# Storing both residual streams with the upper 64 channels one column right

## The chip, the cores and the metric

The program runs on all 8 cores of one Trainium2 chip. The cores do not talk to each other: each computes a stretch of the output tokens. Each core has TensorE (PE, with PEld for its weight loads), VectorE (DVE), ScalarE (ACT), GpSimd (POOL) and SyncE (SP), which run their own instruction lists and meet at semaphores. The metric is the device time in microseconds (us) of the slowest core. Everything is float32.

## The reference, cut to what matters

The input is x of 2048 tokens by 128 channels. A first attention with one softmax over the whole score matrix is added to x. Then a stack of six layers runs on the layer-normed result, and its output is scaled and added:

```python
def shift_tokens(t):
    a, s = jnp.split(t, 2, -1)
    s = jnp.pad(s, ((0, 0), (1, 0), (0, 0)))[:, :-1]
    return jnp.concatenate([a, s], -1)
for i in range(DEPTH):          # 6
    x = attn_layer(shift_tokens(x), Wqkv[i], q_scale[i], k_scale[i], Wo[i]) + x
    x = ffn_layer(shift_tokens(x), ln_g[i], ln_b[i], W1[i], b1[i], W2[i], b2[i]) + x
```

`shift_tokens` leaves channels 0 to 63 alone and takes channels 64 to 127 from the token before. `attn_layer` has 16 heads of 64, normed and rotated queries and keys, and attention in windows of 32 tokens that also see the window before. `ffn_layer` is a layer norm, a projection to 2 x 341, a gated GELU and a projection back to 128. Both branches read the shifted stream, and both are added to the stream as it is, unshifted.

## The kernel before, in words

Each core holds a stream of 512 tokens, four tiles of 128. Up to about 119 us it does the first attention; from then on it runs the six layers. The work of the layers is a list of 20 entries e = (layer, tile), 4 tiles in the first two layers and 3 in the others. All engines loop over the same step number n, and in step n they work on several entries: TensorE projects entry n, does scores and probabilities of entry n - 1, and output and feed-forward of entry n - 2. The order within a step is written out by hand at the end of each engine's block; nothing else schedules.

The residual streams lie channel by partition: `xa` is the stream at a layer's start, `xb` the one between attention and feed-forward. Channels are the 128 partitions, tokens the columns. ScalarE makes the shifted operand: `shifted_input(e)` (lines 777 and 778) copies 160 columns of partitions 0 to 63 of `xa`, and the same columns less one of partitions 64 to 127, into `xs[e % 2]`; `ffn_input(e)` (lines 846 and 847) does so with 128 columns of `xb` into `xs2`. TensorE reads `xs` in `projected` (line 519) and in `windows`, and `xs2` in `ffn_tokens`; its transposes are all recorded at line 368.

The order that matters here, from the middle of a step on:

- VectorE: `rotary_queries` (L1055, L1056), `masked_scores` (L1114), row maxima and sums, `inverse_sums` (L1130, L1131), then `attention_residual(n-2)` (L1138, which writes `xb`), `key_norms` and `query_norms` (L1080, L1073), `ffn_statistics` (L1148), `inverse_norms` (L1094, then the eight small instructions L920 to L927 of `rsqrt`), `ffn_normalised` (L1156), `normed_keys` (L1106), `hidden_gated` (L1167).
- Then the step n + 1 begins: `ffn_residual` (L1177, which writes `xa`), in the last layer `result` (L1191), `masked_scores` again.
- GpSimd: after the second L1131 it does `probabilities` (L1285), one `keys_rotated` (L1264) and two `queries_rotated` (L1258), each a 128x512 instruction.
- TensorE: after L1156 and L1106 it does a transpose, `keys_by_channel`, `gate` and `up` (L626), `queries_by_channel`, `down` (L646), `scores` (L569), `keys_by_channel`, `queries` (L519).
- ScalarE: `shifted_input(n)` stands between `values_kept(n-2, 0)` (L838) and `queries_kept(n-1, 0)` (L819); `ffn_input(n-3)` stands after `exponentials(n-2, 0)` (L826) and before `key_squares(n-1, 0)` (L790).

One tile of each layer (`EDGE_TILE`) holds the token before the sequence's start on core 0. There one column of partitions 64 to 127 is multiplied with a flag, by the small instructions L1142 on `xb` and L1183 on `xa`, each behind a wait for the instruction before it.

`need(engine, name, e)` (L266) is a wait until the named semaphore has counted entry e. Waits that do not fit into the instruction itself appear as EVENT_SEMAPHORE on the engine's queue.

Of the kernel before, what the change touches and what calls it, by code (L numbers as in the profile page):

```python
# [106 lines left out]
def program(nc, x, xo, wq, bq, wk, bk, wv, bv, wqkv, qs, ks, wo, lng, lnb, w1, b1, w2, b2, c, wmod,  # L107
# [3 lines left out]
    with ctx:  # L111
# [16 lines left out]
        PAD = W + 1  # L128
        xa = sb("xa", PAD + OWN)
        xb = sb("xb", 1 + OWN)  # L130
# [57 lines left out]
        xs = [buf(P + W), buf(P + W)]  # L188
# [8 lines left out]
        xs2, xn2, xnT = buf(P), buf(P), buf(P)  # L197
# [56 lines left out]
        names = "t_xw t_x2 t_xn t_hg t_ha t_w2 a_xs a_xw a_xs2 a_xnT a_gel v_xb v_rs v_lnx v_h v_xa g_tab".split()  # L254
# [25 lines left out]
        def tile_in(e):  # L280

            l, t = TILES[e]
            return TILES.index((l - 1, t)) if l else -1

# [79 lines left out]
        def _(pe):  # L364
# [150 lines left out]
            def projected(e, part, h, o):  # L515

                pe.wait_ge(s_wqk, 16 * (layer(e) + 1))
                w = 2048 * slot(e) + 1024 * part + 512 * h
                return mm(o, xs[e % 2][:, W:], wqk[:, w:w + 512], start=True, stop=True)  # L519

            def queries(e, h):
                if live(e):
                    need(pe, "a_xs", e)
                    need(pe, *(("a_sqq0", e - 1), ("a_QT0", e - 1))[h])
                    projected(e, 0, h, pq[h]).then_inc(S["t_pq%d" % h], 1)

            def keys(e, h):
                if live(e):
                    need(pe, "a_xs", e)
                    need(pe, *(("a_sqq1", e), ("a_KT0", e - 1))[h])  # L530
                    projected(e, 1, h, pk[h]).then_inc(S["t_pk%d" % h], 1)

            def windows(e):

                if live(e):
                    need(pe, "a_xs", e)
                    need(pe, "v_xa", e - 3)
                    for par in range(2):
                        last = tr(xwp[:, P * par:P * par + P], xs[e % 2][:, W * par:W * par + P])
                    last.then_inc(S["t_xw"], 1)  # L540
# [113 lines left out]
            pe.wait_ge(a_xa, 1)  # L654
# [3 lines left out]
            pe.wait_ge(a_xa, 2)  # L658
# [32 lines left out]
        def _(act):  # L691
# [70 lines left out]
            def before_layers(n, a, b):  # L762

                act.wait_ge(t_x2T, n)
                A(xa[:, PAD + P * a:PAD + P * b], b6[:, 0:P * (b - a)], ACT.Identity, scale=cb1, bias=modT[:, 3:4])\
                    .then_inc(a_xa, 1)

            def shifted_input(e):

                if live(e):  # L770
                    if layer(e) == 0:
                        act.wait_ge(*((v_edge, 1) if tile(e) else (a_xa, 1)))
                    need(act, "v_xa", tile_in(e))
                    for name in ("t_pq0", "t_pq1", "t_pk0", "t_pk1", "t_xw"):
                        need(act, name, e - 2)
                    o = tile(e) * P + (PAD - W)
                    A(xs[e % 2][0:64, :], xa[0:64, o:o + P + W], ACT.Copy)
                    A(xs[e % 2][64:128, :], xa[64:128, o - 1:o - 1 + P + W], ACT.Copy).then_inc(S["a_xs"], 1)
# [61 lines left out]
            def ffn_input(e):  # L840

                if live(e):
                    need(act, "v_xb", e)
                    need(act, "t_x2", e - 1)
# [29 lines left out]
            shifted_input(0)  # L874
            before_layers(2, 1, OT)
            for n in range(0, E + 3):
                query_squares(n - 1, 1)
                if live(n - 2):
                    table_of(ACT.Exp)
                exponentials(n - 2, 0)  # L880
                ffn_input(n - 3)
# [12 lines left out]
                if n > 0:  # L894
                    shifted_input(n)
# [10 lines left out]
        def _(dve):  # L906
# [226 lines left out]
            def attention_residual(e):  # L1133
                if live(e):
                    need(dve, "t_out1", e)
                    need(dve, "a_xs2", e - 1)
                    o = tile(e) * P
                    V.tensor_tensor(xb[:, o + 1:o + 1 + P], op, xa[:, PAD + o:PAD + o + P], ALU.add)\  # L1138
                        .then_inc(S["v_xb"] if tile(e) != EDGE_TILE else v_edge, 1)
                    if tile(e) == EDGE_TILE:  # L1140
                        dve.wait_ge(v_edge, 1 + 2 * layer(e) + 1)
                        V.tensor_scalar(xb[64:128, EDGE:EDGE + 1], xb[64:128, EDGE:EDGE + 1], flag[64:128, :], None,  # L1142
                                        ALU.mult).then_inc(S["v_xb"], 1)
# [28 lines left out]
            def ffn_residual(e):  # L1172
                if live(e):
                    need(dve, "t_w2", e)
                    need(dve, "a_xs", e + 1)
                    o = tile(e) * P
                    V.scalar_tensor_tensor(out=xa[:, PAD + o:PAD + o + P], in0=w2p,  # L1177
                                           scalar=b2T[:, layer(e):layer(e) + 1], in1=xb[:, o + 1:o + 1 + P],
                                           op0=ALU.add, op1=ALU.add)\
                        .then_inc(S["v_xa"] if tile(e) != EDGE_TILE else v_edge, 1)  # L1180
                    if tile(e) == EDGE_TILE:
                        dve.wait_ge(v_edge, 1 + 2 * layer(e) + 2)
                        V.tensor_scalar(xa[64:128, PAD + EDGE - 1:PAD + EDGE], xa[64:128, PAD + EDGE - 1:PAD + EDGE],  # L1183
                                        flag[64:128, :], None, ALU.mult).then_inc(S["v_xa"], 1)

            def result(e):

                if live(e) and layer(e) == L - 1:
                    need(dve, "v_xa", e)
                    o = tile(e) * P  # L1190
                    V.scalar_tensor_tensor(out=x1[:, o:o + P], in0=xa[:, PAD + o:PAD + o + P], scalar=gbf,  # L1191
                                           in1=x1[:, o:o + P], op0=ALU.mult, op1=ALU.add).then_inc(v_fin, 1)
# [5 lines left out]
            dve.wait_ge(a_xa, 2)  # L1198
            V.tensor_scalar(xa[64:128, PAD + EDGE - 1:PAD + EDGE], xa[64:128, PAD + EDGE - 1:PAD + EDGE],
                            flag[64:128, :], None, ALU.mult).then_inc(v_edge, 1)  # L1200
# [29 lines left out]
        def _(pool):  # L1230
# [8 lines left out]
            G.memset(xa[:, 0:PAD], 0.0)  # L1239
# [102 lines left out]
```

## Time and profile before

| what | value |
|---|---|
| time, median of 3 runs | 625.29 us (625.14 to 626.85) |
| profiled execution: span of the slowest core (core 0) | 623.1 us |
| spans of the eight cores | 617.6 to 623.1 us |
| PE busy | 514.7 us (83%) |
| PEld busy | 387.4 us (62%) |
| DVE busy | 451.6 us (72%), 1048 instructions |
| ACT busy | 390.8 us (63%), 742 instructions |
| POOL busy | 254.3 us (41%), 231 instructions |

The span runs from the first to the last instruction of the slowest core in one profiled execution; the time of the runs is 2.2 us above it. Busy is the time in which the engine executes, as a share of the span. No engine is busy all the time: the step is a chain that passes from one engine to the next.

### The profile page before, as it was taken

To read this page: it belongs to the slowest core of one execution; us is meant where nothing else is said; L and a number is where in the kernel's file an instruction comes from. 1 tells how busy PE (TensorE), PEld (TensorE's weight loads), DVE (VectorE), ACT (ScalarE), POOL (GpSimd) and SP (SyncE) were. 2 spreads that over 40 slices of the span, in tenths; PEclk is the share of its full clock that TensorE was granted. 3 is DMA by queue.
4 is the path that set the end of the run, shared out by engine and by line. 5 is a ranking of instruction groups with operands and counts; after the bars stand their busy time and mean duration, and the time that the engine had idled before them with its cause. 6 is when DMAs were issued, how large, how long until landed. Compare 5 with 4: busy or idle time off the path is not lost.

```text
span 623.1 us, 11148 instructions; the slowest of 8 cores (617.6 to 623.1 us)
## 1 busy us (share of the span) xinstructions
PE 514.7 (83%) x3710; PEld 387.4 (62%) x3710; DVE 451.6 (72%) x1048; ACT 390.8 (63%) x742; POOL 254.3 (41%) x231
## 2 busy tenths in 40 slices
PE   3999999655978988989889779779779779779674
PEld 3566665233766876777677567567667667567663
DVE  6565464579769768778778789788788798788642
ACT  2556774145666667757658658668667668667641
POOL 5000000055455355465374474474473464463410
PEclk9999999769778778778779889899789799899896
DMA  6905443000002000101000120003000100000000
GB/s 179 231 9 129 96 143 108 0 0 1 11 2 68 2 2 0 44 2 57 13 1 2 38 72 3 2 0 75 37 1 2 35 2 2 1 2 2 1 1 13
DMA packets 22243, 21.58 MB, mean 35 GB/s; under 512 B 7470, under 2 KB 19372, under 8 KB 21292
## 3 DMA queue, kind: packets, MB, share of 16 engines
q1 hardware_dynamic: 21756, 20.41, 12.2%
q8 instruction: 31, 0.51, 0.3%
q10 hardware_dynamic: 432, 0.46, 0.3%
q14 instruction: 24, 0.20, 0.1%
HBM read 20.67 MB, written 0.20 MB: 33 GB/s over the span
## 4 chain that ended last, share of the span: by engine, by line
PE 51%; DVE 35%; issue 10%; ACT 2%; DMA 1%; DVEq 1%; POOL 0%; SPq 0%; ACTq 0%
PE ps L368 11%; PE ps L626 8%; PE ps L519 7%; PE ps L569 5%; PE ps L467 5%; PE ps L605 5%; DVE arena L1106 4%; DVE small L1080 4%; PE ps L451 3%; DVE small L920 3%; DVE small L1094 3%; DVE small L1130 3%; PE ps L646 3%; DVE arena L1056 2%; PE ps L481 2%
## 5 line engine op out<-in xcount | busy, mean ns | idle before, releaser
L368 PE MATMUL ps<-ident,arena 128*128 128x128 f32 x620 | 113.8, 325 | 84.1 <-DVE arena L1156 44.9
L368 PEld LDWEIGHTS ps<-ident,arena 128*128 128x128 f32 x620 | 86.4, 165 | 121.4 <-DVE arena L1156 53.2
L1278 POOL TENSOR_TENSOR arena<-arena,small 128x512 f32<-128x512 f32 x40 | 41.8, 1046 | 163.9 <-DVE small L1123 163.9
L519 PE MATMUL ps<-wqk,arena 128*128 128x512 f32 x160 | 91.9, 670 | 6.4 <-issue 4.5
L605 PEld LDWEIGHTS ps<-arena,wvo 128*128 128x128 f32 x640 | 78.9, 202 | 9.4 <-issue 9.3
L605 PE MATMUL ps<-arena,wvo 128*128 128x128 f32 x640 | 79.2, 286 | 0.0
L1271 POOL TENSOR_TENSOR arena<-arena,small 128x512 f32<-128x512 f32 x40 | 50.0, 1270 | 35.6 <-DVE small L927 35.6
L819 ACT ACTIVATE QTz<-ps 64x512 f32<-64x512 f32 x80 | 47.3, 591 | 20.7 <-PE ps L368 19.8
L1250 POOL TENSOR_TENSOR arena<-tabb,scl 128x256 f32<-128x256 f32 x20 | 14.6, 732 | 109.1 <-PE ps L368 109.1
L1264 POOL TENSOR_TENSOR arena<-arena 128x512 f32<-128x512 f32 x40 | 50.8, 1269 | 15.7 <-DVE arena L1066 15.7
L569 PEld LDWEIGHTS ps<-KT,QTz 128*64 128x64 f32 x1280 | 43.5, 145 | 21.8 <-issue 17.8
L626 PE MATMUL ps<-arena,w1b 128*128 128x128 f32 (+1 forms) x240 | 51.0, 396 | 1.4 <-ACT arena L854 1.4
L1167 DVE SCALAR_TENSOR_TENSOR arena<-ps,b1c,arena 128x128 f32<-128x128 f32 (+1 forms) x60 | 17.3, 344 | 46.6 <-PE ps L626 43.5
L569 PE MATMUL ps<-KT,QTz 128*64 128x64 f32 x1280 | 48.8, 233 | 2.4 <-issue 1.6
L1258 POOL TENSOR_TENSOR arena<-arena 128x512 f32<-128x512 f32 x40 | 49.8, 1267 | 0.0
L1285 POOL TENSOR_TENSOR arena<-arena,small 128x512 f32<-128x512 f32 x40 | 41.8, 1046 | 17.3 <-DVE small L1131 17.3
L626 PEld LDWEIGHTS ps<-arena,w1b 128*128 128x128 f32 (+1 forms) x240 | 47.5, 286 | 1.7 <-issue 1.7
L590 PE MATMUL ps<-arena 64*128 64x256 f32 x320 | 42.8, 409 | 4.0 <-ACT arena L832 3.7
L1106 DVE TENSOR_TENSOR arena<-arena,small 128x512 f32<-128x512 f32 x40 | 39.3, 983 | 4.1 <-POOL arena L1264 4.1
L519 PEld LDWEIGHTS ps<-wqk,arena 128*128 128x128 f32 x160 | 26.4, 204 | 25.6 <-issue 22.6
L808 ACT ACTIVATE KT<-ps 128x512 f32<-128x512 f32 x40 | 23.9, 597 | 27.9 <-PE ps L368 26.1
L838 ACT ACTIVATE arena<-ps 128x1024 f32<-128x1024 f32 x40 | 40.8, 1019 | 0.5
(129 smaller groups left out, 969.7 us busy)
## 6 DMA issues: line engine op xcount, KB each, us to landing
wqk<-in_L_ffn_Wqkv SPq DMA_DIRECT2D x6, 1024.0 KB, 5.9
arena<-in_L_ffn_Wqkv SPq DMA_DIRECT2D x4, 512.0 KB, 6.0
arena<-in_L_ffn_Wo SPq DMA_DIRECT2D x8, 256.0 KB, 7.2
w1b<-in_L_ffn_W SPq DMA_DIRECT2D x6, 341.0 KB, 3.1
arena<-const_own_mask SPq DMA_DIRECT2D x1, 1216.0 KB, 12.1
arena<-in_L_attn_x SPq DMA_DIRECT2D x4, 256.0 KB, 7.2
tabb<-in_L_ffn_Wqkv SPq DMA_DIRECT2D x2, 512.0 KB, 5.4
wqk<-in_L_ffn_Wo SPq DMA_DIRECT2D x4, 256.0 KB, 6.9
```

The costliest lines, as they stand in the source:

```text
L368: return nc.tensor.transpose(o, i, ident[0:n, 0:n])
L519: return mm(o, xs[e % 2][:, W:], wqk[:, w:w + 512], start=True, stop=True)
L569: last = mm(sc[h][64 * (w % 2):64 * (w % 2) + 64, o:o + 64], Qz[:, p, w, :], K3[:, p, W * w:W * w + NK], start=True, stop=True)
L590: last = mm(yp[h][:, o:o + 256].rearrange("p (a m) -> p a m", a=PR // 2), xw[e % 2][rows, P * par:P * par + P], half_of(pT, e, h)[rows, :] ...
L605: last = mm(op.rearrange("p (w q) -> p w q", w=4), wvo[:, o:o + P], y4[:, :, j // 2, j % 2, :], start=(h == 0 and j == 0), stop=(h == 1 an ...
L626: last = mm(o[0:kn, P * j:P * j + P], w1b[:, w:w + kn], xnT, start=True, stop=True)
L819: last = A(Qz[DH * r:DH * r + DH, :, :, r, :], q4[DH * r:DH * r + DH], ACT.Copy)
L1106: V.tensor_tensor(k_, k_, rk[e % 2][:, 16 + 8 * h:24 + 8 * h][:, :, None] .broadcast_to([P, H // 2, DH]), ALU.mult).then_inc(S["v_kn%d" % ...
L1258: G.tensor_tensor(q_, q_, half_of(qsn, 0, h), ALU.add).then_inc(S["g_qr%d" % h], 1)
L1264: G.tensor_tensor(k_, k_, half_of(ksn, 0, h), ALU.add).then_inc(S["g_kr%d" % h], 1)
L1271: G.tensor_tensor(q_, q_, rk[e % 2][:, 8 * h:8 * h + 8][:, :, None].broadcast_to([P, H // 2, DH]), ALU.mult).then_inc(S["g_qn%d" % h], 1)
L1278: G.tensor_tensor(s_, s_, smax[:, 8 * h:8 * h + 8][:, :, None].broadcast_to([P, H // 2, NK]), ALU.subtract).then_inc(S["g_sub%d" % h], 1)
```

## The change

Partitions 64 to 127 of both streams are stored one column to the right. A plain slice of 128 columns (`shifted`) is then the shifted input, and TensorE reads it from `xa` and `xb` directly. The two functions `shifted_input` and `ffn_input` with their four ScalarE copies per step go, and with them `xs`, `xs2` and their semaphores. What needs the stream unshifted (`unshifted`) now reads or writes two slices of 64 partitions, so one instruction becomes two: in `attention_residual`, `ffn_residual`, `result` and `before_layers`.

```diff
+        def shifted(x, t, n=0):
+            a = x.shape[1] - OWN - 1 + t * P
+            return x[:, a - n:a + P]
+
+        def unshifted(x, t):
+            a = x.shape[1] - OWN - 1 + t * P
+            return x[0:64, a:a + P], x[64:128, a + 1:a + 1 + P]
...
-                return mm(o, xs[e % 2][:, W:], wqk[:, w:w + 512], start=True, stop=True)
+                return mm(o, shifted(xa, tile(e)), wqk[:, w:w + 512], start=True, stop=True)
+
+            def layer_input(e):
+                if layer(e):
+                    need(pe, "v_xa", tile_in(e))
+                else:
+                    pe.wait_ge(*((v_edge, 1) if tile(e) else (a_xa, 2)))
...
             def ffn_tokens(e):
                 if live(e):
-                    need(pe, "a_xs2", e)
                     need(pe, "v_xb", e)
-                    tr(x2p, xs2).then_inc(S["t_x2"], 1)
+                    tr(x2p, shifted(xb, tile(e))).then_inc(S["t_x2"], 1)
...
-            pe.wait_ge(a_xa, 1)
             for t in REST:
                 last = tr(b6[:, P * (t - 1):P * t], x2n[:, t, :])
             last.then_inc(t_x2T, 1)
-            pe.wait_ge(a_xa, 2)
...
             def before_layers(n, a, b):
                 act.wait_ge(t_x2T, n)
-                A(xa[:, PAD + P * a:PAD + P * b], b6[:, 0:P * (b - a)], ACT.Identity, scale=cb1, bias=modT[:, 3:4])\
-                    .then_inc(a_xa, 1)
-
-            def shifted_input(e):
...
-                    A(xs[e % 2][0:64, :], xa[0:64, o:o + P + W], ACT.Copy)
-                    A(xs[e % 2][64:128, :], xa[64:128, o - 1:o - 1 + P + W], ACT.Copy).then_inc(S["a_xs"], 1)
+                for k0, k1 in ((0, 64), (64, 128)):
+                    o = W + P * a + k0 // 64
+                    A(xa[k0:k1, o:o + P * (b - a)], b6[k0:k1, 0:P * (b - a)], ACT.Identity,
+                      scale=cb1[k0:k1, :], bias=modT[k0:k1, 3:4]).then_inc(a_xa, 1)
...
-            def ffn_input(e):
...
-                    A(xs2[0:64, :], xb[0:64, o + 1:o + 1 + P], ACT.Copy)
-                    A(xs2[64:128, :], xb[64:128, o:o + P], ACT.Copy).then_inc(S["a_xs2"], 1)
...
             def attention_residual(e):
                 if live(e):
                     need(dve, "t_out1", e)
-                    need(dve, "a_xs2", e - 1)
-                    o = tile(e) * P
-                    V.tensor_tensor(xb[:, o + 1:o + 1 + P], op, xa[:, PAD + o:PAD + o + P], ALU.add)\
-                        .then_inc(S["v_xb"] if tile(e) != EDGE_TILE else v_edge, 1)
+                    need(dve, "t_x2", e - 1)
+                    for k0, x_, y_ in zip((0, 64), unshifted(xa, tile(e)), unshifted(xb, tile(e))):
+                        last = V.tensor_tensor(y_, op[k0:k0 + 64, :], x_, ALU.add)
+                    last.then_inc(S["v_xb"] if tile(e) != EDGE_TILE else v_edge, 1)
...
             def ffn_residual(e):
                 if live(e):
                     need(dve, "t_w2", e)
-                    need(dve, "a_xs", e + 1)
...
+                    for name in ("t_pq0", "t_pq1", "t_pk0", "t_pk1", "t_xw"):
+                        need(dve, name, e + 1)
+                    for k0, x_, y_ in zip((0, 64), unshifted(xb, tile(e)), unshifted(xa, tile(e))):
+                        last = V.scalar_tensor_tensor(out=y_, in0=w2p[k0:k0 + 64, :],
+                                                      scalar=b2T[k0:k0 + 64, layer(e):layer(e) + 1], in1=x_,
+                                                      op0=ALU.add, op1=ALU.add)
+                    last.then_inc(S["v_xa"] if tile(e) != EDGE_TILE else v_edge, 1)
...
+                    for k0, x_ in zip((0, 64), unshifted(xa, tile(e))):
+                        last = V.scalar_tensor_tensor(out=x1[k0:k0 + 64, o:o + P], in0=x_, scalar=gbf[k0:k0 + 64, :],
+                                                      in1=x1[k0:k0 + 64, o:o + P], op0=ALU.mult, op1=ALU.add)
+                    last.then_inc(v_fin, 1)
```

In `queries`, `keys` and `windows` the wait for `a_xs` becomes `layer_input(e)`: a wait for the `ffn_residual` that wrote this tile in the layer before, which is three entries back from the third layer on and four entries back in the second.

## Rows read from the trace of the kernel before

**Rows 1.** The chain that ended last, shares of the span by engine (the page's part 4).
```profile
PE 51%; DVE 35%; issue 10%; ACT 2%; DMA 1%; DVEq 1%; POOL 0%; SPq 0%; ACTq 0%
```
**Rows 2.** Waits from 200 to 600 us: who waited for whom, us in total, times, longest.
```profile
PEld ps L368 <- DVE arena L1156: 47.1, 18, 3.1
...
ACT arena L846 <- DVE xb L1138: 19.0, 12, 2.2
...
DVE arena L1114 <- PE ps L569: 14.2, 18, 1.9
...
PEld ps L368 <- ACT arena L847: 2.7, 6, 1.0
...
DVE small L1148 <- PE ps L368: 2.0, 5, 1.1
```
**Rows 3.** Timeline, 440 to 450 us, VectorE, ScalarE, weight loads: start, duration, [idle before].
```profile
446.45 0.35 DVE L1177 SCALAR_TENSOR_TENSOR xa<-ps,small,xb 128x128 f32<-128x128 f32 x1 [0.95 <-PE ps L646]
...
447.54 0.69 DVE L1114 TENSOR_TENSOR arena<-ps,maskb 128x512 f32<-128x512 f32 x1 [0.49 <-PE ps L569]
...
447.43 0.33 ACT L778 ACTIVATE arena<-xa 64x160 f32<-64x160 f32 x1
...
447.82 0.30 PEld L519 LDWEIGHTS ps<-wqk,arena 128*128 128x128 f32 x2
```
**Rows 4.** Timeline, a usual step, VectorE and GpSimd, 456 to 462 us.
```profile
456.01 0.20 DVE L1131 RECIPROCAL small<-small 128x8 f32<-128x8 f32 x1
456.13 0.25 DVE L1138 TENSOR_TENSOR xb<-ps,xa 128x128 f32<-128x128 f32 x1
456.30 0.68 DVE L1080 TENSOR_REDUCE small<-arena 128x8 f32<-128x512 f32 x1
...
458.92 0.91 DVE L1094 TENSOR_SCALAR small<-small 128x32 f32<-128x32 f32 x1
459.87 1.19 DVE L920 TENSOR_SCALAR small<-small 128x33 int32<-128x33 int32 x1
...
458.52 2.49 POOL L1258 TENSOR_TENSOR arena<-arena 128x512 f32<-128x512 f32 x2
```
**Rows 5.** The same of a step with the edge tile, 434 to 438 us.
```profile
434.46 2.50 POOL L1258 TENSOR_TENSOR arena<-arena 128x512 f32<-128x512 f32 x2
...
435.24 0.55 DVE L1094 TENSOR_SCALAR small<-small 128x32 f32<-128x32 f32 x1
435.82 1.19 DVE L920 TENSOR_SCALAR small<-small 128x33 int32<-128x33 int32 x1
```
**Rows 6.** The same of a step at a lower TensorE clock, 244 to 248 us.
```profile
244.49 2.49 POOL L1258 TENSOR_TENSOR arena<-arena 128x512 f32<-128x512 f32 x2
...
246.01 1.01 DVE L1094 TENSOR_SCALAR small<-small 128x32 f32<-128x32 f32 x1
```
**Rows 7.** The chain of waits, 458 us: the queue's own wait ahead of L1094.
```profile
458.82 0.05 DVEq L266
```
**Rows 8.** Timeline, start of the layers, 118 to 124 us.
```profile
118.57 0.46 ACT L765 ACTIVATE xa<-ps,small 128x128 f32<-128x128 f32 x1 [6.87 <-PE ps L368]
...
119.84 3.75 PE L519 MATMUL ps<-wqk,arena 128*128 128x512 f32 x4 [1.39 <-issue]
```
**Rows 9.** Timeline, last two steps, 608 to 621 us.
```profile
608.20 0.29 DVE L1138 TENSOR_TENSOR xb<-ps,xa 128x128 f32<-128x128 f32 x1 [2.96 <-PE ps L605]
608.53 0.31 ACT L846 ACTIVATE arena<-xb 64x128 f32<-64x128 f32 x1 [5.04 <-DVE xb L1138]
...
609.21 0.33 PE L368 MATMUL ps<-ident,arena 128*128 128x128 f32 x1 [1.04 <-ACT arena L847]
...
619.21 0.35 DVE L1177 SCALAR_TENSOR_TENSOR xa<-ps,small,xb 128x128 f32<-128x128 f32 x1 [1.80 <-PE ps L646]
...
619.48 0.60 DVE L1191 SCALAR_TENSOR_TENSOR x<-xa,small,x 128x128 f32<-128x128 f32 x2
```
**Rows 10.** Busy time by stretch, core 0: PE, PEld, DVE, ACT, POOL, granted clock, DMA.
```profile
190.00:318.00 128.00, 115.29 (x878) 92.92 (x878) 99.21 (x218) 86.08 (x166) 66.57 (x60) 0.77 0.07 23
318.00:590.00 272.00, 222.86 (x1909) 177.93 (x1909) 220.03 (x470) 189.16 (x360) 140.17 (x126) 0.91 0.06 16
```

More of the change, by code:

```diff
@@ L127, in program @@
         wvo = sb("wvo", L * H * P)
-        PAD = W + 1
-        xa = sb("xa", PAD + OWN)
-        xb = sb("xb", 1 + OWN)
+        xa = sb("xa", W + OWN + 1)
+        xb = sb("xb", OWN + 1)
         x1 = sb("x1", OWN)
@@ L187, in program @@
         off = [0]
-        xs = [buf(P + W), buf(P + W)]
         xw = [buf(2 * P), buf(2 * P)]
@@ L196, in program @@
         ysb = [buf(2048) for _ in range(2)]
-        xs2, xn2, xnT = buf(P), buf(P), buf(P)
+        xn2, xnT = buf(P), buf(P)
         gel, hid = buf(3 * P), buf(3 * P)
@@ L252, in program @@
         v_fin, t_fin, a_fin = sem("v_fin"), sem("t_fin"), sem("a_fin")
-        names = "t_xw t_x2 t_xn t_hg t_ha t_w2 a_xs a_xw a_xs2 a_xnT a_gel v_xb v_rs v_lnx v_h v_xa g_tab".split()
+        names = "t_xw t_x2 t_xn t_hg t_ha t_w2 a_xw a_xnT a_gel v_xb v_rs v_lnx v_h v_xa g_tab".split()
         halved = ("t_pq t_pk t_sc t_trk t_trq t_pT t_y t_out a_sqq a_sqk a_ex a_kcar a_KT a_QT a_pT a_y "
@@ L283, in tile_in, with edge_token @@
             return TILES.index((l - 1, t)) if l else -1
+        def shifted(x, t, n=0):
[4 more added lines that the diff above has]
+            return x[0:64, a:a + P], x[64:128, a + 1:a + 1 + P]
+        def edge_token(x):
+            a = x.shape[1] - OWN + EDGE - 1
+            return x[64:128, a:a + 1]
         @block.sync
@@ L518, in projected @@
                 w = 2048 * slot(e) + 1024 * part + 512 * h
-                return mm(o, xs[e % 2][:, W:], wqk[:, w:w + 512], start=True, stop=True)
+                return mm(o, shifted(xa, tile(e)), wqk[:, w:w + 512], start=True, stop=True)
[4 more added lines that the diff above has]
+                    pe.wait_ge(*((v_edge, 1) if tile(e) else (a_xa, 2)))
             def queries(e, h):
                 if live(e):
-                    need(pe, "a_xs", e)
+                    layer_input(e)
                     need(pe, *(("a_sqq0", e - 1), ("a_QT0", e - 1))[h])
@@ L528, in keys @@
                 if live(e):
-                    need(pe, "a_xs", e)
+                    layer_input(e)
                     need(pe, *(("a_sqq1", e), ("a_KT0", e - 1))[h])
@@ L535, in windows @@
                 if live(e):
-                    need(pe, "a_xs", e)
+                    layer_input(e)
                     need(pe, "v_xa", e - 3)
+                    x_ = shifted(xa, tile(e), W)
                     for par in range(2):
-                        last = tr(xwp[:, P * par:P * par + P], xs[e % 2][:, W * par:W * par + P])
+                        last = tr(xwp[:, P * par:P * par + P], x_[:, W * par:W * par + P])
                     last.then_inc(S["t_xw"], 1)
@@ L873, in _ @@
             before_layers(1, 0, 1)
-            shifted_input(0)
             before_layers(2, 1, OT)
@@ L893, in _ @@
                 values_kept(n - 2, 0)
-                if n > 0:
-                    shifted_input(n)
                 queries_kept(n - 1, 0)
@@ L1197, in _ @@
             rotary_queries(0, 0)
[L1198 to L1200 removed]
+            dve.wait_ge(a_xa, 4)
+            V.tensor_scalar(edge_token(xa), edge_token(xa), flag[64:128, :], None, ALU.mult).then_inc(v_edge, 1)
             for n in range(0, E + 3):
@@ L1238, in _ @@
                 G.memset(k_[:, :], 0.0)
-            G.memset(xa[:, 0:PAD], 0.0)
+            G.memset(xa[:, 0:W + 1], 0.0)
             G.memset(xb[:, :], 0.0).then_inc(g_init, 1)
```

27 lines of the change are left out of this document (4 added, 23 removed).

## The prediction

> **What bounds the kernel now.** I read the chain of waits first, by engine: TensorE and VectorE hold 86% of it, ScalarE 2% [rows 1]. An engine with 2% of the chain gives little when 80 of its instructions go. The waits come next. What concerns the four copies is there, but mostly as ScalarE waiting for VectorE (19.0 us ahead of L846), not as somebody waiting for ScalarE: TensorE's loads wait 2.7 us in 6 steps for L847, and in the same steps they wait 47.1 us in all, 2.6 us each time, for VectorE's L1156 a little later [rows 2]. What TensorE gains ahead of `ffn_tokens` it therefore loses at L1156. VectorE waits for `ffn_tokens` (L1148) only 2.0 us in 5 cases, of which the longest is 1.1, in the last steps; the other four are (2.0 - 1.1) / 4 = 0.23 each [rows 2].
>
> Then the timelines. The period of a step closes so: `queries` on TensorE, VectorE without a gap from L1055 to L1131, then GpSimd, then VectorE's rsqrt to L1106, then TensorE to the next `queries`. The reader is to see the third link. L1094 (128x32) takes 0.91 and L920 (128x33) 1.19, though their neighbours of that size take 0.2. L920 ends at 459.87 + 1.19 = 461.06, and the pair of L1258 on GpSimd ends at 458.52 + 2.49 = 461.01 [rows 4]. In the edge step they end at 437.01 and 436.96 [rows 5], 0.05 apart again. There L1142 has made VectorE later: L1094 starts 0.78 after the pair instead of 0.40, and is 0.36 shorter (0.55 for 0.91). So VectorE stands still until GpSimd is done, and GpSimd was released by the second L1131, which is ahead of `attention_residual`.
>
> **The change, part by part.** Terms are made against the profiled span of 623.1 us; the median of the runs is 2.2 us above it, and I carry these 2.2 unchanged.
>
> The xa copies (two of 0.33 per step): `queries` loads its weights at 447.82, after TensorE's own work, and L778 ends at 447.43 + 0.33 = 447.76 [rows 3]. They are hidden, by 0.06 us only, and nothing is gained behind them, since TensorE has no gap there. Worth 0 in the steady steps.
>
> The xb copies (two of 0.31 per step), with ScalarE's wait for L1138 ahead of them: 0, covered by the 2.6 us that TensorE waits at L1156. `key_squares` and `probs_kept` come up to 0.6 us earlier and meet that same wait.
>
> The second half of `attention_residual`: L1080 starts 0.17 after L1138 [rows 4], so a further one costs 0.17 if instructions of 64 and 128 partitions cost the same; the full 0.25 is the upper end, 0 the lower. It lies in the time that L1094 is held. The cover is 0.40 of L1094's 0.91 or more; in the edge step L1094 may start until the first L1258 ends, at 434.46 + 1.25 = 435.71, and starts at 435.24: cover 0.47 [rows 5]. In the steps at the lower clock it starts at 246.01, is held by the second L1258 and ends at 247.02 for 246.98 [rows 6]: covered too. So 0. With the cover gone it would be 0.17 in 14 steps (20 less the four with 0.23 of wait and the last two): +2.4 us.
> The Trainium skill, "SBUF — State Buffer", section "Who interferes with whom", calls the shared port pair of VectorE and GpSimd an exclusive lock that is held for the whole instruction, so the loser fully blocks; rows 4 and 5 agree, with 0.05 us between the ends. By it the term is 0, and without it the +2.4. It also says that a VectorE instruction with at most one SBUF input, outside the two-port modes, doesn't contend; both new halves of the residuals read one operand from PSUM, so by it they aren't held themselves.
>
> The second half of `ffn_residual`: L1191 follows L1177 by 0.27 [rows 9], so +0.27, between 0 and 0.35. Its waits grow from two to six, of which four stand behind the one that comes last (`t_w2`). A wait in VectorE's queue took 0.05 [rows 7], so +0.20; the lower end is 0 (already counted, or held by the instruction), the upper end 0.15 each if they don't overlap, 0.60. Queued behind is `masked_scores` (L1114), which waits for TensorE's scores anyway: 0.49 in the edge step [rows 3], 14.2 / 18 = 0.79 on the average [rows 2]. 0.27 + 0.20 = 0.47 is just under 0.49. So 0. TensorE's `queries` now wait for `xa`: 446.45 + 0.20 + 0.27 + 0.35 = 447.27, or some 447.5 with the edge instruction, before 447.82 [rows 3]: 0.
>
> Start of the layers: L765 becomes two and the two copies behind it go, ahead of the first `queries`, which stood waiting 1.39 [rows 8]: -0.66 + 0.31 (a ScalarE instruction of 64x128, row of L846 in rows 9) = -0.35; bounds -0.66 and -0.20 (if the half costs L765's 0.46). VectorE's first L1055 waits for these matmuls, so it comes through.
>
> Last entry, `attention_residual` to the transpose, with nothing beside it: now 609.21 - 608.20 = 1.01. After: 0.17 + 0.29 + 0.05 for the semaphore = 0.51, so -0.50 (bounds -0.36 and -0.67) [rows 9].
>
> End: L1177 and two L1191 in a row before the last transpose, each of them now two. 3 x 0.27 = +0.81, and the four waits +0.20 (bounds 0 and 1.65) [rows 9].
>
> Sum: 0 - 0.35 - 0.50 + 0.81 + 0.20 = +0.16. Span 623.3, time 625.5 us.
>
> **The rivals.**
> (A) ScalarE is on the path where the profile shows no wait. `shifted_input` stands ahead of `queries_kept` and `keys_kept`, and `scores` of the first half of the heads need both. If the matmuls between are shorter than shown (their ends are modelled), TensorE follows ScalarE by up to 0.66 a step. For it: the margin of 0.06. Against: VectorE's L1055 to L1131 has no gap that earlier scores could fill, and ScalarE's share of the chain is 2%. If a third of the 0.66 came through in 20 steps: -4.4, 621 us.
> (B) Slower: `ffn_residual` takes the place of the scores as what L1114 waits for. Place: the start of each step on VectorE, the new half and the four waits. It decides from 0.49 us of added time in the six edge steps and 0.79 in the rest. With 0.15 a wait it is 0.87: 6 x 0.38 + 14 x 0.08 = +3.4, 628.9 us. For it: I am 0.02 below the edge. Against: 0.05 was seen.
> (C) TensorE's granted clock. It was 0.77 from 190 to 318 us and 0.91 from 318 to 590 on core 0 [rows 10]; a recorded matmul took 115.29 / 878 = 0.131 and 222.86 / 1909 = 0.117 us, a ratio of 1.12. Some 8 us of a step of 23.5 are TensorE's alone, so a step at the lower level is about 1 us longer (estimate). If two steps more or fewer are spent there, the time moves by 2 us either way, with no cause in the change: 623.4 or 627.5.
> (D) The halves cost more than their pitch and the cover of the GpSimd lock fails at the edge: +2.4 us from above, 627.9. Against: rows 4 and 5.
>
> **How the numbers follow.** Forecast 0.66; (A) 0.07; (B) 0.09; (C) 0.07 on each side; (D) 0.04. What can be told from no change is 0.3%, or 1.9 us: 623.4 to 627.2. The forecast lies inside it with nearly all its weight; (A) and the fast half of (C) are faster; (B), (D) and the slow half of (C) slower, with a part of (B) and (C) inside. That makes 0.13 faster, 0.69 same, 0.18 slower. The range takes in both halves of (C), (D), and most of the way to (B): 622.8 to 628.2.
>
> **What would show it.** Right: the ends of L920 and of the second L1258 still within 0.05 us, L1094 shorter by some 0.17 in the usual step, and VectorE with some 43 instructions more but a step as long as before; ScalarE's wait ahead of L790 in place of that ahead of L846, and 78 instructions fewer there. TensorE's wait for L1156 is as large as before or larger. (B) shows as the idle time ahead of L1114 going to nothing, (A) as steps shorter by 0.2 or more with `scores` earlier after `queries`, (C) as a granted clock of the middle stretch away from 0.77 and 0.91. The forecast is wrong if the steps from 345 to 580 us are longer or shorter by over 0.1 us each at the same clock.

## The result, and the profile after

The changed kernel takes 630.02 us (median of 4 runs, 628.57 to 631.20), the kernel before 625.21 in the same comparison (median of 4 runs, 622.73 to 626.85). The ratio is 1.0097, with a 95% interval from 1.0071 to 1.0122: the change made the kernel about 1% slower. The forecast was 625.5, with a range to 628.2. Some executions of any of these kernels take 3 to 5% longer as a whole, with a lower granted clock on part of the cores: every ratio in this document leaves them out, while the medians are over all runs.

The page of the changed kernel, its span line, part 1 and the engine shares of part 4:

```profile
span 628.5 us, 11059 instructions; the slowest of 8 cores (623.4 to 628.5 us)
...
PE 519.7 (83%) x3710; PEld 393.6 (63%) x3710; DVE 459.9 (73%) x1091; ACT 366.6 (58%) x664; POOL 254.3 (40%) x231
...
PE 50%; DVE 35%; issue 10%; POOL 1%; DMA 1%; ACT 1%; DVEq 1%; POOLq 0%; SPq 0%; ACTq 0%
```

ScalarE has 78 instructions and 24 us of work fewer, VectorE 43 instructions and 8 us more: the counts follow from the diff. The chain looks as before [rows 1]. PE's busy time grew by 5.0 us with the very same 3710 instructions, and that is the first hint: the same work on TensorE took longer.

The first and the last L1149 (`ffn_normalised`, L1156 before) of 17 steps, in the timelines of the two kernels. The changed kernel:

```profile
176.63 0.41 DVE L1149 TENSOR_SCALAR arena<-ps,small 128x128 f32<-128x128 f32 x1
...
584.66 0.41 DVE L1149 TENSOR_SCALAR arena<-ps,small 128x128 f32<-128x128 f32 x1
```

The kernel before:

```profile
176.62 0.41 DVE L1156 TENSOR_SCALAR arena<-ps,small 128x128 f32<-128x128 f32 x1
...
579.83 0.41 DVE L1156 TENSOR_SCALAR arena<-ps,small 128x128 f32<-128x128 f32 x1
```

Up to here the two are level (176.63 and 176.62). The 17 steps take 408.03 us instead of 403.21, so +4.82. What follows the last of them adds 43.84 - 43.27 = +0.57. Together that is the 5.4 us between the spans. The loss is in the steps: +4.01 in the last ten of them, and +0.81 in the seven before, where one step of 25.05 us stands against one of 24.09.

Busy time by stretch, core 0 of the changed kernel (PE, PEld, DVE, ACT, POOL, granted clock, DMA):

```profile
190.00:318.00 128.00, 115.00 (x873) 93.25 (x872) 101.11 (x227) 78.64 (x143) 65.59 (x59) 0.76 0.08 23
318.00:590.00 272.00, 225.58 (x1867) 181.16 (x1866) 220.38 (x487) 171.53 (x309) 140.55 (x126) 0.85 0.05 16
```

In the first stretch the granted clock is as before (0.76 for 0.77). In the second it is 0.85 where it was 0.91 [rows 10], and not on core 0 alone: it is 0.85 on all eight cores of the changed kernel and 0.90 to 0.92 on the eight of the kernel before.

The last ten of the steps took 23.81 to 23.90 us each; before, they lay between 22.20 and 24.05, with a mean of 23.47. The same view, cut at the starts of L1156 and L1149, gives the clock of single steps. Three steps of the kernel before, then one of the changed kernel:

```profile
510.67:532.87 22.20, 17.60 (x166) 13.68 (x166) 19.34 (x41) 16.41 (x31) 12.28 (x11) 1.00 0.01 2
532.87:556.29 23.42, 19.16 (x166) 15.22 (x166) 19.11 (x40) 16.30 (x31) 12.27 (x11) 0.93 0.00 1
486.67:510.67 24.00, 20.18 (x166) 16.16 (x166) 19.09 (x42) 16.30 (x31) 12.28 (x11) 0.86 0.08 23
...
536.86:560.76 23.90, 19.95 (x166) 15.98 (x166) 19.38 (x43) 15.05 (x27) 12.27 (x11) 0.86 0.00 1
```

The length of a step goes with its clock. Of the ten steps before, one had 1.00 (22.20 us), six had 0.93 (23.12 to 23.54) and three had 0.86 (23.98 to 24.05). In the changed kernel all ten have 0.86. Set against a step of the same clock, a changed step is even 0.1 to 0.2 us shorter: what it lost is the steps with 1.00 and 0.93.

Now the place in the step. Waits from 200 to 600 us, changed kernel (who waited for whom, us in total, times, longest):

```profile
PEld ps L380 <- DVE arena L1149: 51.8, 17, 3.7
...
DVE arena L1107 <- PE ps L588: 7.0, 14, 1.8
```

Timeline of a step of the changed kernel, 458 to 466 us:

```profile
458.53 0.20 DVE L1124 RECIPROCAL small<-small 128x8 f32<-128x8 f32 x1
458.65 0.55 DVE L1131 TENSOR_TENSOR xb<-ps,xa 64x128 f32<-64x128 f32 x2
...
459.23 0.69 DVE L1073 TENSOR_REDUCE small<-arena 128x8 f32<-128x512 f32 x1
...
459.45 0.59 ACT L838 ACTIVATE arena<-ps 128x512 f32<-128x512 f32 x1
...
460.50 2.09 PE L609 MATMUL ps<-arena 64*128 64x256 f32 x16
...
461.04 2.49 POOL L1253 TENSOR_TENSOR arena<-arena 128x512 f32<-128x512 f32 x2
...
461.98 0.37 DVE L1087 TENSOR_SCALAR small<-small 128x32 f32<-128x32 f32 x1
462.39 1.18 DVE L913 TENSOR_SCALAR small<-small 128x33 int32<-128x33 int32 x1
...
465.20 0.41 DVE L1149 TENSOR_SCALAR arena<-ps,small 128x128 f32<-128x128 f32 x1
...
465.67 0.47 PE L380 MATMUL ps<-ident,arena 128*128 128x128 f32 x1 [3.08 <-DVE arena L1149]
```

And the same ScalarE row and TensorE rows of the kernel before, in the step whose VectorE rows are [rows 4]:

```profile
457.57 1.15 ACT L832 ACTIVATE arena<-ps 128x512 f32<-128x512 f32 x2
...
458.42 2.00 PE L590 MATMUL ps<-arena 64*128 64x256 f32 x16 [0.33 <-ACT arena L832]
...
463.15 0.47 PE L368 MATMUL ps<-ident,arena 128*128 128x128 f32 x1 [2.74 <-DVE arena L1156]
```

Count both from the second reciprocal (L1131 before, 456.01 in [rows 4]; L1124 after, 458.53). L1149 comes 6.67 us behind it, before it was 462.69 - 456.01 = 6.68: VectorE and GpSimd are not slower. But TensorE's products with the values (L609, L590 before) start 1.97 us behind it instead of 2.41. ScalarE, which hands the transposed probabilities on (L838, L832 before), starts that 0.92 us behind the reciprocal instead of 1.56, since it no longer stands behind the two copies of `xb`. TensorE is done 0.4 us earlier and then idles for 3.08 us instead of 2.74.

What the clock does in that idle stretch and behind it, changed kernel, 441 to 444 us (granted clock is the third number from the end):

```profile
441.00:442.00 1.00, 0.20 (x1) 0.18 (x1) 0.93 (x4) 0.00 (x0) 0.63 (x1) 0.62 0.00 0
442.00:443.00 1.00, 0.27 (x1) 0.00 (x0) 1.00 (x2) 0.69 (x2) 1.00 (x2) 0.50 0.00 0
443.00:444.00 1.00, 0.98 (x5) 0.98 (x6) 1.00 (x2) 0.05 (x1) 0.86 (x1) 0.50 0.00 0
```

It falls to 0.50 (the 1.2 GHz level) by the end of the idle stretch. The transposes and `gate` and `up`, which are the step's TensorE part of the chain, start at half speed:

```profile
443.02 1.12 PE L380 MATMUL ps<-ident,arena 128*128 128x128 f32 x4 [0.75 <-DVE arena L1099]
443.93 2.77 PE L644 MATMUL ps<-arena,w1b 128*128 128x128 f32 x12
```

At the upper level these take 0.66 and 1.49 us, as the rows of the sixteen fillers below show. The kernel before isn't free of it: nine of its last ten steps have the lower level too, but most of them for a shorter time, so that their mean is 0.93 and not 0.86.

### The profile page after: what moved, and what is told of

It is laid out like the page before. It is cut to its first block, busy times and chain, and to the rows that moved or that the text cites. A ratio compares the mean times of both kernels' runs of the same rounds, so it can differ in the third digit from the quotient of the medians.

```text
span 628.5 us, 11059 instructions; the slowest of 8 cores (623.4 to 628.5 us)
## 1 busy us (share of the span) xinstructions
PE 519.7 (83%) x3710; PEld 393.6 (63%) x3710; DVE 459.9 (73%) x1091; ACT 366.6 (58%) x664; POOL 254.3 (40%) x231
## 4 chain that ended last, share of the span: by engine, by line
PE 50%; DVE 35%; issue 10%; POOL 1%; DMA 1%; ACT 1%; DVEq 1%; POOLq 0%; SPq 0%; ACTq 0%
PE ps L380 11%; PE ps L644 8%; PE ps L531 6%; PE ps L588 5%; PE ps L624 5%; PE ps L479 5%; DVE small L1073 4%; DVE arena L1099 4%; PE ps L463 3%; DVE small L913 3%; DVE small L1123 3%; PE ps L664 2%; DVE small L1066 2%; PE ps L493 2%; PE ps L512 2%
## 5 line engine op out<-in xcount | busy, mean ns | idle before, releaser
L380 PEld LDWEIGHTS ps<-ident,arena 128*128 128x128 f32 x560 | 84.4, 176 | 121.5 <-DVE arena L1149 58.7
L531 PE MATMUL ps<-wqk,xa 128*128 128x512 f32 x160 | 87.2, 650 | 5.6 <-issue 5.6
L644 PE MATMUL ps<-arena,w1b 128*128 128x128 f32 (+1 forms) x240 | 52.5, 405 | 1.8 <-ACT arena L851 1.8
L644 PEld LDWEIGHTS ps<-arena,w1b 128*128 128x128 f32 (+1 forms) x240 | 49.2, 295 | 2.1 <-issue 2.1
L1253 POOL TENSOR_TENSOR arena<-arena 128x512 f32<-128x512 f32 x40 | 49.9, 1268 | 0.0
L609 PE MATMUL ps<-arena 64*128 64x256 f32 x320 | 45.3, 425 | 0.0
L796 ACT ACTIVATE arena<-ps 128x512 f32<-128x512 f32 x40 | 23.5, 588 | 35.1 <-PE ps L531 35.1
```

The costliest lines, as they stand in the source:

```text
L380: return nc.tensor.transpose(o, i, ident[0:n, 0:n])
L531: return mm(o, shifted(xa, tile(e)), wqk[:, w:w + 512], start=True, stop=True)
L609: last = mm(yp[h][:, o:o + 256].rearrange("p (a m) -> p a m", a=PR // 2), xw[e % 2][rows, P * par:P * par + P], half_of(pT, e, h)[rows, :] ...
L644: last = mm(o[0:kn, P * j:P * j + P], w1b[:, w:w + kn], xnT, start=True, stop=True)
L1253: G.tensor_tensor(q_, q_, half_of(qsn, 0, h), ALU.add).then_inc(S["g_qr%d" % h], 1)
```

## The experiments

Three theories stood against each other. (1) The longer idle stretch brings the lower clock level into more steps. (2) The added VectorE instructions and waits cost the time. (3) TensorE reads its operands slower from the streams than from the copies. In each comparison the kernel before ran beside on the same chip; its medians were 625.74, 623.31 and 624.35 us in the three of them, so the ratios are what to compare.

**The two halves of the change, each alone.** Each half still needs both residuals as two instructions, since one of the streams that they read or write is stored in two slices; so the halves share the added VectorE instructions, and their ratios needn't multiply to that of the whole. The xb half:

```diff
-                    tr(x2p, xs2).then_inc(S["t_x2"], 1)
+                    tr(x2p, xb[:, tile(e) * P:tile(e) * P + P]).then_inc(S["t_x2"], 1)
...
-                ffn_input(n - 3)
```

> The xb half of the change alone (the xa copies stay). Theory 1, the clock: TensorE ends its probabilities-times-values work earlier because ScalarE no longer stands behind the xb copies, so its idle time ahead of L1149 (L1156 before) grows from 2.5 to 2.75 us to about 3.1, and each step then starts at TensorE's lower level; the steps of the last stretch become 23.9 us each, and the time is 629 to 631 us like the whole change. Theory 2, the added VectorE instructions and waits: the xb half has three of the four added instructions of a step, so half to three quarters of the 4.8 us, 627.5 to 629, with the idle time as before. Theory 3, TensorE reads its operand slower from the streams than from the copies: only one transpose of some 60 instructions reads xb, so 625 to 626.

Measured: 629.47 us, ratio 1.0063 (1.0042 to 1.0083), as theory 1 had it.

The xa half (`xb` as before, with its two copies):

```diff
-                return mm(o, xs[e % 2][:, W:], wqk[:, w:w + 512], start=True, stop=True)
+                return mm(o, shifted(xa, tile(e)), wqk[:, w:w + 512], start=True, stop=True)
...
-                if n > 0:
-                    shifted_input(n)
```

> The xa half of the change alone (the xb copies stay). Theory 1: ScalarE still holds back the relay of the probabilities behind the xb copies, the idle time stays at 2.5 to 2.75 us and the mixture of steps between 22.2 and 24.1 us stays: 624.5 to 626. Theory 2: the waits and the halves of ffn_residual are here, so 627 to 629. Theory 3: the projections (8 of the long matmuls of a step) read xa, so 629 to 631.

Measured: 618.74 us, ratio 0.9899 (0.9855 to 0.9943). The loss comes with the xb half, and the xa half is faster than the kernel before, which theory 1 hadn't expected (624.5 to 626). Theory 3 falls: the long matmuls read `xa` here. The waits of `ffn_residual` are here too.

Waits from 318 to 590 us and busy time of the same stretch, core 0. The xb half:

```profile
PE ps L372 <- DVE arena L1150: 35.4, 12, 3.0
...
318.00:590.00 272.00, 223.32 (x1855) 180.25 (x1856) 220.47 (x485) 178.39 (x329) 138.75 (x124) 0.87 0.05 16
```

The xa half:

```profile
PE ps L380 <- DVE arena L1161: 26.5, 12, 2.5
...
318.00:590.00 272.00, 219.96 (x1982) 177.33 (x1981) 224.58 (x501) 184.71 (x342) 140.37 (x126) 0.94 0.05 16
```

The idle stretch is 35.4 / 12 = 2.95 us in the one and 26.5 / 12 = 2.21 in the other, the granted clock 0.87 and 0.94. The kernel before has 2.57 and 0.91. The xa half is below the kernel before, and its idle stretch is the shorter one: the second instruction of `attention_residual` makes `xb` later, so the copies, and with them the probabilities and the products with the values, come later as well. In the step at 450 us of the xa half the products (L609) start at 451.45, 2.70 us behind the reciprocal at 448.75, where it was 2.41 before and 1.97 in the changed kernel. That these 0.3 us bring the whole gain is argued here and tried with the split residuals below.

**The xb copies put back, unread**, and as its control **the xa copies put back, unread**. To the changed kernel:

```diff
+            def copies_unused(e):
+                if live(e):
+                    need(act, "v_xb", e)
+                    o = tile(e) * P
+                    A(xs2[0:64, :], xb[0:64, o:o + P], ACT.Copy)
+                    A(xs2[64:128, :], xb[64:128, o + 1:o + 1 + P], ACT.Copy).then_inc(S["a_xs2"], 1)
...
                 exponentials(n - 2, 0)
+                copies_unused(n - 3)
                 key_squares(n - 1, 0)
...
+                    need(dve, "a_xs2", e - 1)
```

> The whole change, with the two ScalarE copies of xb put back in their old place in ScalarE's order; nobody reads what they write, TensorE reads the stream directly. Theory 1: the idle time ahead of L1149 goes back towards 2.7 us and the time to 624.5 to 626.5, although work was added. Theory 2 and theory 3: 630 us, as the changed kernel.

Measured: 620.06 us, ratio 0.9911 (0.9875 to 0.9946): the way that theory 1 said, and below its 624.5 to 626.5. `attention_residual` is split here as it is in the xa half, and `xb` and the products come as late (2.72 us behind the reciprocal).

The control has the same with 160 columns of `xa`, ahead of `queries_kept(n - 1, 0)`:

> The changed kernel with the two copies of xa put back in their old place in ScalarE's order, unread. It is the control for the copies of xb put back (620.1 us): as much ScalarE work, but in a place where TensorE has no idle stretch. Theory 1: the idle time ahead of L1149 stays at 3.1 us and the time at 629 to 632. If any added ScalarE work raised TensorE's clock, or if the steps need ScalarE to be slow in general, 620 to 622.

Measured: 630.12 us, ratio 1.0099 (1.0072 to 1.0126).

Two copies that nobody reads, put ahead of the probabilities, take some 10 us off; two larger ones elsewhere in ScalarE's order take nothing. It isn't the load on ScalarE, it is where TensorE's idle stretch begins. The same views, xb copies put back:

```profile
PE ps L380 <- DVE arena L1158: 28.8, 12, 2.4
...
318.00:590.00 272.00, 220.62 (x1972) 177.33 (x1974) 225.56 (x498) 182.23 (x341) 141.63 (x127) 0.94 0.05 16
```

xa copies put back:

```profile
PE ps L381 <- DVE arena L1161: 35.6, 12, 3.2
...
318.00:590.00 272.00, 222.29 (x1875) 180.46 (x1877) 220.64 (x485) 177.90 (x329) 137.97 (x123) 0.87 0.06 16
```

The first has 2.40 us of idle time and a clock of 0.94, the second 2.97 and 0.87. In the first, TensorE also waits 0.76 us a step ahead of its products (9.1 us in 12 steps), which with the 2.40 makes more than the 2.98 of the changed kernel: the idle time hasn't gone, it is broken up by 2 us of matmuls.

**The VectorE instructions alone**, in the kernel before, at the old columns, with all four copies. Both residuals split:

```diff
-                    V.tensor_tensor(xb[:, o + 1:o + 1 + P], op, xa[:, PAD + o:PAD + o + P], ALU.add)\
-                        .then_inc(S["v_xb"] if tile(e) != EDGE_TILE else v_edge, 1)
+                    for k0 in (0, 64):
+                        last = V.tensor_tensor(xb[k0:k0 + 64, o + 1:o + 1 + P], op[k0:k0 + 64, :],
+                                               xa[k0:k0 + 64, PAD + o:PAD + o + P], ALU.add)
+                    last.then_inc(S["v_xb"] if tile(e) != EDGE_TILE else v_edge, 1)
```

> The kernel before with nothing changed but attention_residual and ffn_residual, each as two instructions of 64 partitions, at the old columns; all four copies stay. Theory 2, the added VectorE instructions cost: 628 to 631 us. Theory 1, the clock: the xb copies now start 0.25 us later, so the relay of the probabilities and TensorE's products with the values end later, the idle time ahead of L1156 shrinks from 2.5 to 2.75 us to 2.2 to 2.5, as in the xa half alone, and the time comes to 617 to 621, although only work was added.

Measured: 622.75 us, ratio 0.9990 (0.9972 to 1.0007). The 628 to 631 of theory 2 didn't come, but the 617 to 621 of theory 1 didn't either, so this run alone doesn't separate a cost of the added instructions from a gain by the clock. The trace has the idle stretch that was expected (2.20 to 2.46 us), and something that eats a part of the gain. Timeline of core 4, 441 to 445 us, a step with the edge tile:

```profile
441.20 0.72 DVE L1180 SCALAR_TENSOR_TENSOR xa<-ps,small,xb 64x128 f32<-64x128 f32 x2 [0.49 <-PE ps L646]
...
442.20 0.34 ACT L777 ACTIVATE arena<-xa 64x160 f32<-64x160 f32 x1 [0.58 <-DVE xa L1187]
442.55 0.33 ACT L778 ACTIVATE arena<-xa 64x160 f32<-64x160 f32 x1
442.94 0.30 PEld L519 LDWEIGHTS ps<-wqk,arena 128*128 128x128 f32 x2 [0.34 <-ACT arena L778]
...
444.10 0.69 DVE L1055 TENSOR_TENSOR arena<-ps,arena 128x512 f32<-128x512 f32 x1 [0.40 <-PE ps L519]
```

Here is the wait for which the prediction had found a margin of 0.06 us: the split `ffn_residual` is later, the xa copies wait for it, `queries` waits for the copies, and VectorE for `queries`. The xa half of the change takes this relay away: it has the same two splits and is at 0.9899. The waits that the trace shows are small, though: from 318 to 590 us on core 0 VectorE waits 1.5 us for `queries` where it waited 0.5 before, so they explain about 1 us in twelve steps, and the rest of the difference stays open. What is left without the second split was tried with only `attention_residual` split:

> The kernel before with attention_residual alone as two instructions (ffn_residual whole, all four copies kept). Splitting both gave 622.75 us, as the kernel before, although the idle time ahead of L1156 fell to 2.2 to 2.46 us; its trace shows L777 and then queries late behind the split ffn_residual, VectorE's first L1055 of a step waiting 0.40 us. Theory 1: without that second split the steps keep the short idle time and lose the lateness: 617 to 620 us, as the xa half alone (618.7). Theory 2: half of the added instructions, no faster than 622.

Measured: 621.35 us, ratio 0.9946 (0.9925 to 0.9967): faster than the kernel before, as theory 1 says in sign, but less than the 617 to 620 expected. In its profile cores 0, 1, 6 and 7 span 620 to 622 us with a clock of 0.79 from 190 to 318 us, and cores 2 and 5 span 613 and 614 us, like those of the xa half, with 0.94 and 0.95 in that stretch. Between the two groups the difference is a third value of the clock, of which more below. But cores 3 and 4, without it, span 618 and 616 us, so it isn't the whole reason; why the time missed the size that theory 1 gave stays open.

**Work in the idle stretch.** Eight, then sixteen transposes of the identity, whose output is overwritten unread, in the changed kernel and in the kernel before:

```diff
+            def filler(e, k):
+                if live(e):
+                    need(pe, "a_xw", e + 2)
+                    for _ in range(k):
+                        tr(xnp, ident[:, :])
...
                 values(n - 1, 0)
+                filler(n - 2, 8)
                 normed_by_channel(n - 2)
```

> The changed kernel with eight transposes of the identity on TensorE per step, in the idle stretch between the products with the values and the wait for L1149; their output is overwritten unread. Theory 1: the stretch is broken, TensorE stays at its upper level into gate and up, the steps come down to 22.2 us or so (the shortest that either kernel shows), 20 steps x 1.2 to 1.7 = 24 to 34 us less, and even half of that is 618 us or less. Theory 2 and 3: 630 us or more, since only work is added.

Measured: 616.22 us, ratio 0.9856 (0.9819 to 0.9894). Clearly faster, and below the 618 that theory 1 had as its upper end, but the 22.2 us step came only one time in four (four steps in a row took 23.36, 23.12, 22.18 and 23.52), so the 24 to 34 us weren't reached.

> The kernel before with eight transposes of the identity per step in TensorE's idle stretch, output overwritten unread. Theory 1: idle time ahead of L1156 about 1.2 to 1.5 us, time as that of the changed kernel with the same filler, 615 to 618 us, so with the clock held alike the change itself is worth 0 +- 2. If the change has a cost of its own beside the clock (theory 2 or 3), this one is 3 us or more faster than the changed kernel with the filler.

Measured: 616.24 us, ratio 0.9893 (0.9872 to 0.9915). The changed kernel with eight had 0.9856 in another comparison, and the two intervals overlap.

> The changed kernel with sixteen such transposes per step. With eight, one step in four ran at the upper level throughout (22.2 us) and three did not (23.1 to 23.5), with 1.5 us idle before L1149. Theory 1: with 0.5 us or less idle there, all steps come to 22.2, 20 x 0.8 = 16 us less than with eight, 600 us. Against it: if the short idle time between L1149's transpose and the next (0.9 us) is enough to lower the clock, 610 to 616; if the sixteen delay the transpose after L1149, more.

Measured: 599.62, 600.16 and 602.55 us in three runs (a fourth took 630.27, and the median over the four is 601.36), ratio 0.9639 (0.9611 to 0.9667).

> The kernel before with sixteen. Theory 1: within 2 us of the changed kernel with sixteen, 600 us or so. Since here TensorE ends its products 0.4 us later, the sixteen may delay L1156's transpose by up to 0.3 us a step, then up to 6 us more than the changed kernel with sixteen.

Measured: 599.94 us, ratio 0.9629 (0.9613 to 0.9646).

This is the version that beats both kernels, by 4%, with 16 more useless matmuls a step. Busy time of the changed kernel with sixteen, core 0, and a step's end in its timeline (core 5):

```profile
318.00:590.00 272.00, 235.41 (x2188) 185.69 (x2186) 226.89 (x517) 175.99 (x317) 137.84 (x123) 1.00 0.06 16
...
442.41 1.97 PE L380 MATMUL ps<-ident 128*128 128x128 f32 x16 [0.46 <-ACT arena L810]
445.04 0.33 PE L380 MATMUL ps<-ident,arena 128*128 128x128 f32 x1 [0.66 <-DVE arena L1156]
446.26 0.66 PE L380 MATMUL ps<-ident,arena 128*128 128x128 f32 x4 [0.90 <-DVE arena L1106]
446.76 1.49 PE L644 MATMUL ps<-arena,w1b 128*128 128x128 f32 x12
```

The kernel before with sixteen, core 0:

```profile
318.00:590.00 272.00, 236.14 (x2187) 187.54 (x2186) 222.10 (x491) 191.69 (x364) 137.81 (x123) 1.00 0.05 16
```

The clock is 1.00 throughout (the 2.4 GHz level). The twelve matmuls of `gate` and `up` take 1.49 us, in the changed kernel they took 2.77. All steps are 22.16 to 22.23 us long in either kernel, but for one of 22.39 in the changed one. With the clock held, the change costs nothing in a step, with all of its VectorE instructions and its reads from the streams in place: this is the run that rules out theories 2 and 3.

The traces of the stretch from 318 to 590 us, core 0, side by side (idle time is the wait of PE for L1149 or its like, the total over its count; `time over before` is the ratio of the whole runs):

| kernel | idle stretch, us | granted clock | time over before |
|---|---|---|---|
| changed | 35.8 / 12 = 2.98 | 0.85 | 1.0097 |
| changed, xa copies back | 2.97 | 0.87 | 1.0099 |
| xb half | 2.95 | 0.87 | 1.0063 |
| before | 30.8 / 12 = 2.57 | 0.91 | 1 |
| changed, xb copies back | 2.40 | 0.94 | 0.9911 |
| `attention_residual` split | 28.5 / 12 = 2.38 | 0.92 | 0.9946 |
| both residuals split | 26.0 / 11 = 2.36 | 0.94 | 0.9990 |
| xa half | 2.21 | 0.94 | 0.9899 |
| changed, 8 fillers | 17.2 / 11 = 1.56 | 0.94 | 0.9856 |
| before, 8 fillers | 15.5 / 11 = 1.41 | 0.94 | 0.9893 |
| changed, 16 fillers | 8.9 / 12 = 0.74 | 1.00 | 0.9639 |
| before, 16 fillers | 7.3 / 12 = 0.61 | 1.00 | 0.9629 |

The clock goes with the idle stretch, in coarse steps and but for one row, while ScalarE's work goes up and down. The time follows the clock at both ends of the table; among the rows with 2.2 to 2.4 us it doesn't, since the split residuals alone gained less than their clock promises.

Two rows of the views that the table is made from, the kernel before and the changed one, from 318 to 590 us:

```profile
PE ps L368 <- DVE arena L1156: 30.8, 12, 2.7
...
PE ps L380 <- DVE arena L1149: 35.8, 12, 3.3
```

## Why the prediction was wrong

**The step that failed** is the one on the xb copies: "0, covered by the 2.6 us that TensorE waits at L1156". The cover is real: L1149 stands 6.67 us behind the reciprocal as it did. But I took an idle stretch on TensorE as something that costs nothing however long it gets. The 0.4 us that TensorE gained ahead of it went into the stretch, and the lower clock level, which nine of the last ten steps already had in part, now took more of them: all ten have 0.86, where one had 1.00, six 0.93 and three 0.86. That is most of the +4.82 us in 17 steps, where I had 0: +4.01 in those ten. How 0.4 us of idle time more make the lower level last longer is not shown by any run.

The same error stands in rival (C), which put the clock down as something that moves the time "with no cause in the change". The size that it gave, about 1 us for a step with the lower level, was near for a step at 0.93 (0.9 to 1.3 us above the one of 22.20) and too small for one at 0.86 (1.8), and the 8 us of TensorE's own time in it were given without a row. Its sign of recognition, a clock away from 0.91 in the middle stretch, is what the profile shows. It needed a cause, and [rows 2] had it: the wait for L1156 was in the text as a cushion. The prediction even lists a wait for L1156 as large as before or larger among the signs of being right; it did get larger, and that was the loss.

The Trainium skill, "TensorE: Matmul & The Clock Gate", section "Why this matters for your kernels", warns of idle gaps between bursts of matmuls, after which the clock goes back to its lower level. The runs here agree in kind (idle 2.98 us and 0.85, idle 0.74 us and 1.00), and the clock fell here in three steps of four with an idle stretch of 1.56 us too. Read against [rows 2], this would have been a rival with a cause.

**The other steps.**
- The prediction reads TensorE's waits for L847 and for L1156 as waits of the same steps. [rows 2] has the first in 6 steps and the second in 18; the argument, that L1156 comes later, stands.
- The xa copies, 0: with the xb half alone they are there, and without them, in the whole change, it is no faster (1.0063 and 1.0097), so this held. But the relay was hidden by a hair: between both residuals split (0.9990) and the xa half (0.9899), where the copies of `xb` stay, the time falls by 0.9% with them.
- The lock between VectorE and GpSimd: held. L913 ends at 462.39 + 1.18 = 463.57, the pair L1253 at 461.04 + 2.49 = 463.53, so 0.04 apart. L1087 (L1094 before) takes 0.37 for 0.91, so 0.54 less, where the prediction had 0.17.
- The second half of `attention_residual` was taken at 0.17 us and costs 0.41: L1073 starts 0.58 after L1131's first, L1080 started 0.17 after L1138 [rows 4]. The cover held all the same, as L913 still waits for GpSimd's end.
- The second half of `ffn_residual` with its waits, covered by the scores: held. The waits of L1107 shrank from 14.2 us in 18 steps to 7.0 in 14, but in the edge step at 449 us it starts 1.09 us behind the start of L1171 (450.10 and 449.01), as L1114 did behind L1177 [rows 3]. Rival (B) didn't come about: in the end of the kernel below, L1171 starts 0.03 after TensorE's last matmul, so the four added waits cost nothing where I had 0.20.
- Rival (A) is out for the changed kernel: with the clock held by sixteen fillers, ScalarE's relief didn't shorten a step (22.18 us with and without it). Rival (D): the halves did cost more than their pitch, as it said, and the lock still covered them.
- Start of the layers, -0.35: TensorE's wait ahead of the first `queries` went from 1.39 [rows 8] to 1.15, so -0.24.
- Last entry, -0.50, and end, +1.01. The end of the changed kernel:

```profile
613.62 0.59 DVE L1131 TENSOR_TENSOR xb<-ps,xa 64x128 f32<-64x128 f32 x2 [2.11 <-PE ps L624]
614.27 0.33 PE L380 MATMUL ps<-ident,xb 128*128 128x128 f32 x1 [0.69 <-DVE xb L1131]
...
622.56 0.91 PE L664 MATMUL ps<-arena,w2b 128*128 128x128 f32 x6 [1.05 <-DVE arena L1160]
...
623.50 0.71 DVE L1171 SCALAR_TENSOR_TENSOR xa<-ps,small,xb 64x128 f32<-64x128 f32 x2 [1.09 <-PE ps L664]
...
624.25 1.45 DVE L1186 SCALAR_TENSOR_TENSOR x<-xa,small,x 64x128 f32<-64x128 f32 x4
```

From `attention_residual` to the transpose it is 0.65 us for 1.01, so -0.36. From L1171 to the last L1186's end it is 2.20 for 0.87 [rows 9], so +1.33 where the prediction had +0.81 and +0.20 for waits, with a spacing of (1.45 - 0.35) / 3 = 0.37 for 64 partitions where 128 had 0.27.

## What to carry to other kernels

An idle stretch of TensorE is not a free cushion: before crediting an edit with "hidden by the wait behind it", ask whether it makes that wait longer, and read the granted clock right behind it. Where two kernels differ by a per cent and their steps take turns between a few lengths, compare the granted clock of the same stretch first, step by step; a filler in TensorE's longest wait is a cheap experiment that separates the clock from everything else, and here it was the best version. Splitting an instruction by partitions cost more here than a second instruction at the spacing of the whole one (0.41 us for 0.17, 0.37 for 0.27).

## What the runs showed of the hardware

- Sixteen transposes a step that do nothing took 4% off both kernels: 599.94 us for the kernel before, with a granted clock of 1.00 and steps of 22.2 us.
- Steps of the same work took 22.2 us at a granted clock of 1.00, 23.1 to 23.5 at 0.93 and 23.8 to 24.05 at 0.86 (last ten steps, core 0, kernel before and changed kernel).
- The clock took a third value. In the kernel before, core 0, at the lower clock of [rows 6], one microsecond:

```profile
236.00:237.00 1.00, 1.00 (x31) 1.00 (x32) 1.00 (x3) 0.68 (x2) 0.00 (x0) 0.81 0.00 0
```

It is 0.81 with TensorE busy all the time, and in the changed kernel core 0 has the stretch from 190 to 318 us at 0.76 on the average. Some cores had it and some not, in both kernels: core 5, at 0.94 before and 0.89 after in that stretch, went from 617.6 to 623.4 us, as much as core 0, so it didn't make the difference here. What brings it about wasn't tried.
- What stays open: which of the steps the lower level falls into, and for how long. With eight fillers and in the xa half one step in four is at 1.00, in the xb half one in three at 0.93 and the others at 0.86, in the changed kernel all are at 0.86 and in the kernel before there is no order. The idle stretch alone (1.56 us and 2.21 us, both with 0.94) doesn't order these.
